# The product with W3 of a feed-forward stage, summed in four ranges of its inner width instead of five

**Profiler page.** The page is one execution under the profiler, slowest core; times in us unless marked ns, Lnnn a source line. Parts: engine busy times, 40 slices in busy tenths (PEclk is TensorE's granted clock), DMA queues, the critical chain, the costliest instruction groups (busy, mean ns, idle before and its releaser), DMA issues. The chain is left out here.

```text
span 1348.4 us, 12174 instructions
## 1 busy us (share of the span) xinstructions
PE 1154.3 (86%) x3736; PEld 498.1 (37%) x3736; DVE 1115.0 (83%) x1284; ACT 796.0 (59%) x991; POOL 582.3 (43%) x454
## 2 busy tenths in 40 slices
PE   6768888888658798897879978899988989998998
PEld 3433333332224343343334322333333434346543
DVE  7877888886799999999757689999999999994311
ACT  1047888888698878897411467656665665551100
POOL 0265666663200000000000068999999997990000
PEclk9959999999879899998879989999999999997999
DMA  7000000000000100020000600100071020110000
GB/s 272 1 1 1 2 2 2 1 1 2 16 17 16 32 16 13 0 77 1 0 18 0 237 22 9 41 9 16 24 242 39 16 102 8 39 44 1 9 23 32
DMA packets 30992, 47.26 MB, mean 35 GB/s; under 512 B 8368, under 2 KB 16816, under 8 KB 30672
## 3 DMA queue, kind: packets, MB, share of 16 engines
q1 hardware_dynamic: 30928, 46.47, 10.2%
HBM read 44.10 MB, written 2.23 MB: 34 GB/s over the span
## 5 line engine op out<-in xcount | busy, mean ns | idle before, releaser
L1084 POOL TENSOR_TENSOR arena<-arena 128x1024 f32<-128x1024 f32 x128 | 300.1, 2357 | 45.5 <-DVE arena L863 45.0
L863 DVE TENSOR_TENSOR_SCAN arena<-psum,arena 128x1024 f32<-128x1024 f32 x128 | 290.2, 2278 | 3.1 <-POOL arena L1071 3.1
L1616 PE MATMUL psum<-arena 128*128 128x512 f32 x512 | 254.5, 614 | 18.4 <-POOL arena L1084 17.8
L1306 ACT ACTIVATE psum<-arena 128x512 f32<-128x512 f32 (+1 forms) x256 | 166.3, 682 | 155.9 <-DVE arena L863 155.1
L1172 ACT ACTIVATE arena<-arena 128x1024 f32<-128x1024 f32 (+2 forms) x210 | 223.9, 1107 | 51.3 <-DVE arena L708 37.8
L708 DVE SCALAR_TENSOR_TENSOR arena<-arena 128x1024 f32<-128x1024 f32 (+2 forms) x182 | 207.3, 1193 | 0.0
L639 DVE TENSOR_REDUCE arena<-psum 128x1 f32<-128x512 f32 x256 | 169.8, 685 | 41.1 <-PE psum L1412 38.7
L1526 PE MATMUL psum<-arena 128*128 128x512 f32 (+1 forms) x352 | 163.4, 625 | 17.4 <-ACT arena L1207 17.4
L977 POOL TENSOR_TENSOR arena<-arena 128x4 f32<-128x4 f32 x8 | 8.9, 1115 | 378.3 <-DVE arena L532 378.3
L1616 PEld LDWEIGHTS psum<-arena 128*128 128x128 f32 x512 | 95.7, 194 | 161.0 <-issue 106.2
L1123 ACT ACTIVATE arena<-psum 128x1024 f32<-128x1024 f32 x128 | 126.1, 1021 | 39.1 <-PE psum L1430 38.9
(11 more groups left out here) (151 smaller groups left out, 1503.7 us busy)
## 6 DMA issues: line engine op xcount, KB each, us to landing
arena<-rows SPq DMA_DIRECT2D x32, 512.0 KB, 7.8
arena<-w SPq DMA_DIRECT2D x20, 256.0 KB, 3.0
arena<-w_in SPq DMA_DIRECT2D x16, 256.0 KB, 2.8
arena<-w_out SPq DMA_DIRECT2D x4, 1024.0 KB, 5.6
arena<-w SPq DMA_DIRECT2D x1, 2752.0 KB, 18.4
arena<-x SPq DMA_DIRECT2D x2, 1024.0 KB, 9.2
arena<-arena SPq DMA_DIRECT2D x128, 1.0 KB, 1.7
arena<-w_in SPq DMA_DIRECT2D x1, 2048.0 KB, 8.3
```

The costliest lines, as they stand in the source:

```text
L863: V.tensor_tensor_scan(HF_[:, q % HN, :], bank(2 + 2 * (q % 2), 2), db.rearrange("p n t -> p (n t)"), 0.0, ALU.mult, ALU.add).then_inc(sca ...
L1084: G_.tensor_tensor(G[q % GN], HF_[:, q % HN, :], CR[:, 2 * p:2 * p + 2, :].rearrange("p n t -> p (n t)"), ALU.mult)\
L1306: A.activation(psum[:, at_ + h:at_ + S], D[k % 2][:, h:S], ACT.Exp, scale=AC[:, NS * (k % DC) + n:NS * (k % DC) + n + 1]).then_inc(da_done, 1)
L1616: mm = T.matmul(bank(YS), ident, G[q % GN][:, h * S:h * S + S], start=False, stop=(p == PER - 1 and h == 1))
```

**Old kernel.**

| what | before |
|---|---|
| time, median of 3 runs | 1350.11 us (1350.0 to 1350.65) |
| profiled execution: its time / its span | 1350.23 us / 1348.4 us |
| TensorE (PE) busy | 1154.3 us, 86% |
| VectorE (DVE) busy | 1115.0 us, 83% |
| ScalarE (ACT) busy | 796.0 us, 59% |
| products with W3 (L1511), records | 176, for 88 products |
| additions to X (L757) | 40, median 686 ns |
| idle time of VectorE before L757, released by L1511 | 17.4 us, 17 times |

**Computes.**

```python
def nf4_quant_dequant(w):            # blocks of 64, 16 code values
    flat = w.reshape(-1, 64)
    absmax = jnp.max(jnp.abs(flat), axis=1, keepdims=True)
    normalized = flat / jnp.where(absmax == 0, 1.0, absmax)
    bounds = (NF4_CODE[:-1] + NF4_CODE[1:]) * 0.5
    idx = jnp.searchsorted(bounds, normalized)
    return (NF4_CODE[idx] * absmax).reshape(shape)
...
# x: (2, 512, 512); w1, w2: (1376, 512); w3: (512, 1376); all float32
gate = jnp.einsum('bsd,hd->bsh', x, dq1)
up = jnp.einsum('bsd,hd->bsh', x, dq2)
h = jax.nn.silu(gate) * up
return jnp.einsum('bsh,dh->bsd', h, dq3)
...
x = x + _L0_ffn_ref(_layernorm(x), w1, w2, w3)
x = x + _L1_attn_ref(_layernorm(x), ...)
```

**Modification.** The second and third range become one of four blocks. The parts of range 0 keep their places; every later range stands behind the transposes of the unit that holds its last blocks. The number of ranges, NR, falls to four, which `plan`, `out_tile` and the waits take up.

```diff
-Y_RANGES = ((0, 4), (4, 6), (6, 8), (8, 10), (10, NH))
+Y_RANGES = ((0, 4), (4, 8), (8, 10), (10, NH))
 NR = len(Y_RANGES)
 Y_BEHIND = {(W12, 5): [(0, 0), (0, 1)], (W12, 6): [(0, 2)], (W12, 7): [(0, 3), (0, 4)], (W12, 8): [(0, 5)],
             (W12, 9): [(0, 6)], (W12, 10): [(0, 7)]}
-Y_BEHIND.update({(W3, k): [(k - 1, i) for i in range(NT)] for k in range(2, len(PAIRS))})
+Y_BEHIND.update({(W3, k): [(k - 2, i) for i in range(NT)] for k in range(3, len(PAIRS))})
```

**Outcome.** Run time stayed within half a per cent, up by 0.34%.

The kernel takes 1353.95 us (median of 20 runs) against 1349.34 us before (20 runs): ratio 1.0034, with a 95% interval of 1.0025 to 1.0042, so 3.4 to 5.7 us slower.

A forecast was written before the change was run, and what follows sets the result against it. VectorE was taken to set the pace until its last de-quantizing step, then TensorE. About 6.3 us gained ahead, then TensorE's longer chain, put the last range about 4 us later: 1354.1 us, range 1351.8 to 1356.0.

The forecast's parts named there:

- The gain: Ahead of the third W3 unit's scaling, seven VectorE additions and two waits fall away: about 6.3 us, an earlier range start.
- The loss: From the joined range on, TensorE is one chain of products, transposes and copies; the last range begins about 4 us later.
- slow start: At the joined range's start, TensorE runs at about half its pace after an idle stretch: about 3.1 us lost.
- The additions of the joined range: VectorE's additions there come at most every 3.4 us; its edge steps end earlier, and what they gain is off the path.
- The way to no loss: Joined range at full pace and 7 us earlier: last range within 0.5 us of before, 1350.5 us; within 0.2% given 0.18.

**Why the prediction was right.**

The main cause: the 16 products of blocks 4 and 5 had run at 620 to 638 us, behind W3's second unit, in time that TensorE otherwise idles while VectorE de-quantizes the third unit. Joined with blocks 6 and 7 they can only start when the third unit is scaled, transposed and copied. From there TensorE is in one chain to the last range, and 16 more products of 0.86 us, 13.7 us, stand in it: the range takes 15.25 us longer than the one that stood there before. The eight additions saved bring its start forward by 6.35 us, and a shorter gap, shorter waits and a full pace behind it give back 5.85, too little together: the last range comes 3.05 us later. With four of the joined range's products put back into the idle time the last range came 3.45 us earlier, which is four times 0.86, and the kernel took 1349.0 us, ratio 1.0003 (0.9987 to 1.0018) to the kernel before.

Point by point:

- *The gain: seven additions and two waits of VectorE fall away ahead of the third unit's scaling, about 6.3 us.* Right: from the second unit's scaling to the third's it takes 18.90 us where it took 25.25. With the eight additions of the second range made one column wide in the kernel before (the other 511 columns left out), all else left as it was, the kernel took 1342.9 us (ratio 0.9957): the additions were a real price on VectorE's path.
- *The loss: one chain of TensorE from the joined range on.* Right, and near in its terms: the joined range 29.70 us where 30.5 were given with the slow start, the fourth unit's transposes and copies 1.7 where 2 were estimated, its range 13.8 to the next transposes where 13.7 were given, and 1.35 from there to the last range where 1.2 were given. The last range came 3.05 us later by the distance from the second scaling, where about 4 were forecast.
- *The additions of the joined range stand behind none of this.* Right: with them made one column wide in the changed kernel, the last range stayed where it was (69.02 for 69.01 us behind the second scaling) and the time at 1353.42 us, ratio 1.0024 to the kernel before.
- *The slow start, 3.1 us of the joined range.* Right in kind, somewhat too large: TensorE had been idle for 17.24 us, and the granted clock was 0.50, 1.2 GHz, over the transposes and the start of the range. The windows of the changed kernel (stretch, its length, busy time of PE, PEld, DVE, ACT, POOL, granted clock):

```profile
624.00:634.00 10.00, 0.00 (x0) 0.00 (x0) 10.00 (x10) 8.96 (x11) 0.00 (x0) 0.50 0.00 0
634.00:641.00 7.00, 5.70 (x13) 3.26 (x14) 6.17 (x9) 6.45 (x9) 0.00 (x0) 0.50 0.00 0
...
644.00:648.00 4.00, 4.00 (x11) 1.78 (x10) 2.86 (x4) 1.66 (x2) 0.00 (x0) 1.00 0.00 0
```

  It cost 29.70 less 32 times 0.86, 2.2 us. The transposes took 0.93 us longer (1.97 for the 1.04 of those of the second unit), but that doesn't show at the start of the range, which comes 3.55 us behind the scaling where it was 3.56. It is no new loss: the kernel before paid 2.8 us of it, one unit later, where its next range took 16.79 us and that of the changed kernel 13.97. No run took the slow start away, so what that would give back is not shown. The Trainium skill, TensorE: Matmul & The Clock Gate, section "What's actually happening", says that the lower clock is the default and that activity releases the higher one; the windows above agree, 0.50 without work and 1.00 in the range.
- *The way to no loss: the joined range at full pace and 7 us earlier.* Neither came: it started at the lower clock and 6.35 us earlier.

That the forecast of 1354.1 us is within 0.2 us of the measured 1353.95 is in part luck. The forecast was 4.0 us on top of 1350.11; the runs gave 4.6 on top of 1349.34, and the traces show 3.05 of it at the last range.

What the prediction didn't separate: joining does two things, and the placement is only one of them. With five ranges and only the place of the second range changed, TensorE started right behind the third unit's transposes, 1.05 us earlier than in the changed kernel, the last range came 1.43 us later than before, and the kernel took 1350.5 us (ratio 1.0006, 0.9994 to 1.0019). With the joined range kept, but its wait for the copies put behind its first two products, it took 1349.69 us (ratio 1.0001, 0.9988 to 1.0014), and in the trace the last range came 1.33 us earlier than in the changed kernel. So the moved products use up a little more than what the additions gave, and the wait for the copies adds to it: of the 3.05 us it makes 1.3 by the trace, and by the runs no loss is shown without it. The intervals are too wide to split the 4.6 us of the runs further.

What stays open is a rest of the size. In the traces the changed kernel loses 2.77 us up to the next layer norm; its runs give 3.4 to 5.7. With the wait moved the trace shows 1.59 us behind the kernel before, its runs 0.1, with an interval up to 1.9. One trace is one execution: from the statistics of that layer norm to the end of the span, where the programs of all eight kernels are alike, the traces took from 654.7 to 659.0 us. In seven of the eight traces the last four records of the stage took 3.5 to 3.8 us, at the lower clock, in one 1.95 us; if that differs from execution to execution, single traces can be off by 1.5 us, but how often it does was not measured.

**What to carry to other kernels.**

Before two pieces of work are joined to save a step of the busy engine, look at when the inputs of the later piece are ready: the earlier piece then waits for them too, and idle time that was filled with it is lost. Price the joined work in the stretch where its engine sets the end (here 13.7 us of products against 6.35 us of additions), not by the busy shares: from 614 to 658 us of the kernel before VectorE was busy for 41.26 us and TensorE for 33.77, which makes VectorE look like the only price. A range may begin with what it already has (here that took the ratio from 1.0034 to 1.0001): the wait for late inputs belongs ahead of the first product that reads them, not ahead of the range.

**What the runs showed of the hardware.**

TensorE's clock fell in a gap of 4.01 us. With 13 products, of which nothing is used, put ahead of the joined range, so that they ended 4.01 us ahead of the next work, the granted clock was 1.00, then 0.83, then 0.50 in three successive stretches of 4 us, and eight transposes took 1.97 us where they take 1.04 at the full clock. After 2.5 us of waiting, the last four records of the stage ran at or near the lower clock in seven of eight traces (3.47 to 3.75 us in place of 1.95), and why the eighth differs is not shown: 0.56 granted over 692 to 696 us in the changed kernel, 1.00 over 689 to 692 us in the kernel with only the place of the second range changed.

```profile
692.00:696.00 4.00, 3.48 (x4) 0.97 (x4) 1.62 (x4) 0.00 (x0) 0.55 (x1) 0.56 0.00 0
```

```profile
689.00:692.00 3.00, 1.95 (x4) 0.67 (x4) 2.14 (x4) 0.00 (x0) 0.93 (x1) 1.00 0.00 0
```

The first row is of the changed kernel, the second of that with the placement alone. And kernels that are alike up to W3's second unit reached it between 612.1 and 615.2 us, so that places 3 us apart in two traces can be the same place.
